# Inner weights behind the second rows on one queue, and the second half of the tap products behind both turns of rows

**Profiler page.** The page is one execution under the profiler, slowest core; times in us unless marked ns, Lnnn a source line. Parts: engine busy times, 40 slices in busy tenths (PEclk is TensorE's granted clock), DMA queues, the critical chain, the costliest instruction groups (busy, mean ns, idle before and its releaser), DMA issues.

```text
span 112.5 us, 2293 instructions; the slowest of 8 cores (110.7 to 112.5 us)
## 1 busy us (share of the span) xinstructions
PE 103.3 (92%) x848; PEld 92.5 (82%) x848; DVE 77.4 (69%) x229; ACT 54.9 (49%) x122; POOL 42.9 (38%) x78
## 2 busy tenths in 40 slices
PE   3999699999998999999998799999999979999991
PEld 3988589999997688878976598987689877889890
DVE  0059597746897999959177698977464747598871
ACT  0344418376899979313439267750262110395500
POOL 6337865689739330096824301020313004002200
PEclk9999967999999999999999999999999999999999
DMA  1815779940000000000000000000000000000001
GB/s 45 132 69 125 129 199 318 277 178 6 3 9 0 0 0 0 6 0 0 0 6 0 0 0 6 0 0 3 0 0 0 6 0 0 0 0 0 6 0 47
DMA packets 2365, 4.41 MB, mean 39 GB/s; under 512 B 537, under 2 KB 1329, under 8 KB 2226
## 3 DMA queue, kind: packets, MB, share of 16 engines
q1 hardware_dynamic: 1904, 4.03, 14.0%
q10 hardware_dynamic: 450, 0.23, 0.9%
HBM read 4.13 MB, written 0.13 MB: 38 GB/s over the span
## 4 chain that ended last, share of the span: by engine, by line
PE 57%; DVE 20%; ACT 7%; DMA 5%; POOL 4%; issue 4%; DVEq 0%
PE convA L1207 7%; PE convB L1207 6%; DMA x<-in_x 5%; PE stateEven L1311 4%; PE turnA L1207 3%; PE stateOdd L1573 3%; PE small L1238 3%; PE convC L1207 3%; POOL lr L374 3%; PE stateOdd L1311 2%; PE convC L1479 2%; PE turnB L1207 2%; DVE xs L1073 2%; DVE bst L1010 2%; DVE xc L1085 2%
## 5 line engine op out<-in xcount | busy, mean ns | idle before, releaser
L374 POOL TENSOR_TENSOR lr<-lv,minus_half 128x1 f32<-128x1 f32 (+1 forms) x10 | 7.5, 754 | 17.8 <-DVE lv L1012 15.2
L1319 PE MATMUL stateEven<-WxT 128*128 128x256 f32 x64 | 10.1, 295 | 0.0
L508 POOL TENSOR_SCALAR xc<-xc 128x512 f32<-128x512 f32 x4 | 2.5, 616 | 19.0 <-ACT xc L720 19.0
L1319 PE MATMUL stateEven<-ident 128*128 128x128 f32 x38 | 8.0, 383 | 1.7 <-POOL ident L369 1.7
L1319 PEld LDWEIGHTS stateEven<-ident 128*128 128x128 f32 x38 | 7.2, 288 | 1.8 <-POOL ident L369 1.7
L1319 PEld LDWEIGHTS stateEven<-WxT 128*128 128x128 f32 x64 | 8.5, 193 | 0.1
L791 DVE BATCH_NORM_STATS2 bst<-x 128x6 f32<-128x128 f32 x16 | 3.5, 278 | 6.9 <-DMA x<-in_x 6.9
L1085 DVE SCALAR_TENSOR_TENSOR xc<-xc,xs 128x512 f32<-128x512 f32 (+1 forms) x10 | 6.0, 619 | 0.8
L1573 PE MATMUL stateOdd<-wdn,xc 128*128 128x128 f32 x32 | 5.3, 294 | 0.2 <-DVE xc L1085 0.2
L485 POOL TENSOR_TENSOR M<-M,Sb 128x512 f32<-128x512 f32 x2 | 2.5, 1266 | 7.3 <-DVE M L953 7.3
L1311 PE MATMUL stateEven<-xs,h 128*128 128x256 f32 (+1 forms) x16 | 4.9, 398 | 0.2 <-DVE xs L931 0.2
(11 more groups left out here) (342 smaller groups left out, 298.6 us busy)
## 6 DMA issues: line engine op xcount, KB each, us to landing
x<-in_x SPq DMA_DIRECT2D x4, 256.0 KB, 5.4
gu_raw<-in_gu SPq DMA_DIRECT2D x1, 1024.0 KB, 12.6
wzbc<-in_wzbc SPq DMA_DIRECT2D x1, 640.0 KB, 10.0
wdn<-in_dn SPq DMA_DIRECT2D x1, 512.0 KB
attw<-in_att SPq DMA_DIRECT2D x1, 256.0 KB
y<-in_wx ACTq DMA_DIRECT2D x1, 128.0 KB
y<-in_wxt SPq DMA_DIRECT2D x1, 128.0 KB
conv_bias<-in_bias SPq DMA_DIRECT2D x1, 128.0 KB
```

Source lines behind the costliest of these rows:

```text
L374: pool.tensor_tensor(dst, src, minus_half[:, 0:n], ALU.pow).then_inc(done[1], 1)
L1319: pe.matmul(pZ[0][:, 0:rows.shape[1]], weights, rows, start=True, stop=True)
```

**Old kernel.**

| | before |
|---|---|
| time, median of 3 runs | 113.91 us (113.36 to 114.03) |
| the profiled execution's own time | 114.23 us |
| its span on the slowest core (core 0) | 112.5 us |
| spans of cores 0 to 7 | 112.5, 110.7, 110.8, 112.4, 111.9, 112.0, 112.2, 112.2 us |
| mean granted TensorE clock of cores 0 to 7 | 0.985, 1.0, 1.0, 0.985, 0.985, 0.985, 0.985, 0.985 |
| TensorE matmul busy | 103.3 us (92%) |
| VectorE, ScalarE, GpSimd busy | 77.4, 54.9, 42.9 us |
| TensorE in the chain that ended last | 57% |

**Reference program.**

```python
h = _rms(hidden, g_in)             # hidden: layernorm(x), x is (4, 512, 128)
proj = h @ W_in.T
x = proj[..., o1:o2]               # 256 inner channels
xt = jnp.transpose(x, (0, 2, 1))
xc = jax.lax.conv_general_dilated(xt, conv_w, (1,), [(D_CONV - 1, 0)],
         feature_group_count=D_INNER, ...)          # 4 taps for each channel
x = jax.nn.silu(jnp.transpose(xc + conv_b[None, :, None], (0, 2, 1)))
```

**Modification.** The inner weights `wx` (128 KB) are no longer issued by ScalarE beside the rows, but on SyncE's queue behind the second group of rows. The second half of the tap products goes behind the turns of both first groups on TensorE, and its rounding behind the rounding of the second group's rows on ScalarE. Three filler matmuls stand between the two turns, in place of one ahead of the first. VectorE normalizes all four tiles of the second group; GpSimd no longer does two of them.

```diff
@@ sync
             for g in range(2):
                 sp.dma_start(x[:, 4 * g:4 * g + 4, :], x_win[:, 4 * g:4 * g + 4, :]).then_inc(x_in[g], 16)
+            sp.dma_start(wx[:, :, :], wx_d).then_inc(wx_in, 16)
             sp.wait_ge(x_in[1], 16)
             sp.wait_ge(wx_in, 2 * 16)
@@ gpsimd
             power(lr[:, 4:8], lv[:, 4:8], 4, (ln_var, ln_rstd), 2)
-            pool.wait_ge(ln_rstd, 2)
-            for i in (6, 7):
-                ins = pool.tensor_scalar(h[:, i, :], x[:, i, :], mv[:, i, 0:1], lr[:, i:i + 1], ALU.subtract, ALU.mult)
-            ins.then_inc(h_pool, 1)
@@ scalar
             act.dma_start(cols[:, :], cols_d).then_inc(col_in, 16)
-            act.dma_start(wx[:, :, :], wx_d).then_inc(wx_in, 16)
             act.dma_start(win_dt[:, :], wdt_d).then_inc(wx_in, 16)
...
             rounded_taps(0)
-            rounded_taps(1)
             act.wait_ge(hT_psum, 1)
             copy(hP[:, HI, PAD, :], pT[0][:, :], h0_hi, col("gin"))
             rounded(1)
+            rounded_taps(1)
@@ vector
             normalize(0)
-            normalize(1, 2)
+            normalize(1)
@@ tensor
             def turn(g):
                 pe.wait_ge(h_ready, (1, 2, 3, 4)[g])
-                if g == 1:
-                    pe.wait_ge(h_pool, 1)
...
             scaled_taps(0).then_inc(wtap_made, 1)
-            pe.wait_ge(diag_pool, 1)
-            scaled_taps(1).then_inc(wtap_made, 1)
-            keep_busy(1, ident[:, :], ident[:, :])
             turn(0)
             pe.wait_ge(wm_made, 1)
             pe.matmul(pS[:, H:2 * H], win_dt[:, :], Wm[:, :], start=True, stop=True)
+            keep_busy(3, ident[:, :], ident[:, :])
             turn(1)
+            pe.wait_ge(diag_pool, 1)
+            scaled_taps(1).then_inc(wtap_made, 1)
```

More of the change, by code:

```diff
@@ L249, in hybrid_layer @@
             "diag_act diag_pool wxu_hi wxu_made wtap_made wtap_hi wtap_lo brow_made wm_psum wm_made wc_psum wc_hi wc_made wBC_hi wBC_made gu_hi gu_made db2_made gub_made")
-        h_pool = sem("h_pool")
         ln_var, ln_rstd, ln_shift, h_ready, hT_psum, hT_hi, hT_ready, own_var, own_rstd, res_coef, res_ready = sems(
```

**Forecast.** Bound by a chain of waits (rows' transfer, GpSimd's normalizing, TensorE to the first convolution) and by the clock drop; 0.97 - 0.37 - 0.2 = 0.4 us later, balanced by rows 0.2 to 0.4 us earlier: 114.0 us, range 112.5 to 115.1.

**Outcome.** Run time went down by 0.84%.

The kernel after takes 113.47 us (median of 20 executions, 111.97 to 121.43), the kernel before 113.89 us (median of 20, 113.36 to 114.43). The ratio of the compared executions is 0.9916, with a 95% interval of 0.9891 to 0.9942: 0.8% faster. Over the 18 other than those two the mean is 113.47 us, against 113.90 us of the 20 before: 0.4% less (0.0 to 0.8%). So 0.8% is at the upper side of what the change gives.

The account below looks back on a forecast made before the run.

Parts of the forecast that it names:

- The drop: Between 14 and 20 us the granted clock falls to 0.50 for some 3.5 us, costing about 1.5 us.
- the two cores without it: Two cores at clock 1.0, with spans of 110.7 and 110.8 us, separated from the others by the drop.
- the slowest core sets the time: Whole kernel: the clock was expected to fall on some core, and the slowest core to set the time.
- I expect the clock to fall on some core after it, a little earlier than today: After a new hole of about 1.3 us, between about 9.65 and 11 us, some core's clock falls.
- a new hole of 1.3 us ahead of the first turn: TensorE, where the moved taps stood: a hole of about 1.3 us opens between about 9.65 and 11 us.
- Its strongest way to the other side: Clock falls on no core, first convolution at full speed, kernel takes 112.5 us; faster by over 1% had 0.29.
- The balance of the way to the convolution: Way to the first convolution: 0.97 - 0.37 - 0.2 = 0.4 us later, balanced by the rows' earlier transfer.
- rows that land 0.2 to 0.4 us earlier: Rows' transfer, with only the first rows' half on its queue and without 128 KB beside it: 0.2 to 0.4 us earlier.
- VectorE in place of GpSimd: Normalizing before the second turn: all eight tiles end near 12.35 us, 0.44 us earlier than GpSimd.
- The moved taps: Between second turn and convolution: 0.97 us of TensorE work added, against a slack of 0.37 us.
- the fillers between the turns: Ahead of the second turn: new filler of about 0.75 us eats half of the 0.44 us won.

**Why the prediction missed.**

The forecast was 114.0 us, no change; measured were 113.47 us and a ratio of 0.9916, 0.8% less. By the means of 18 executions after and 20 before, 113.47 and 113.90 us, it is 0.4% less (0.0 to 0.8%), so the gain of the whole change is small and barely clear of noise. What moved beyond noise is how often TensorE's clock falls.

**The cause of the gain is TensorE's clock on the slowest core.** In 37 of 37 executions of the kernel before, the slowest core was one whose granted clock had fallen to 0.50 for some 3.5 us (mean clock 0.985 or less; called a drop here). Its 91 core executions with a drop had a mean span of 111.76 us, its 205 without one 110.29 us: a drop costs about 1.5 us. With eight cores and 31% each, at least one had it in each of the 37. In the kernel after, 16 of 144 core executions had a drop (11%), and 6 of 18 executions had none on any core; these 6 took 112.55 us on average, the other 12 took 113.93 us. That TensorE's hole of 1.0 us ahead of its second turn of rows (its transposes) started the early drop, the one at 14 to 18 us, is shown by filling it in the kernel before and changing nothing else: the share of core executions with a drop fell to 7% with three matmuls whose result isn't used and to 10% with seven turns, and the time to 0.9937 and 0.9930. With the hole shortened to 0.28 us, by VectorE normalizing the two tiles that GpSimd did, it was 13% (4 of 32).

**What was right.** The drop was found, its place, its price of 1.5 us, and that the two cores without it showed what there was to win. That the slowest core sets the time was right too. And at full clock the change does nothing: core executions without a drop have 110.40 us after and 110.29 us before.

**The step that failed.** "I expect the clock to fall on some core after it, a little earlier than today": a new hole of 1.3 us ahead of the first turn, where the moved tap products had stood, was to take the old one's place with the clock as well. It came, 1.30 us long on core 0 and 0.72 to 1.28 us on the others, but none of the eight profiled cores lost its clock after it. Five of eight profiled cores of the kernel before did, after a hole of 0.99 us. The early hole may not be harmless: with the change's three fillers between the turns taken out, one of eight profiled cores fell 1.3 us behind it, right behind a second hole of 0.29 us, and its convolution started 1.6 us late. In the kernel after, all drops together, the late ones at 62 to 67 us with them, come to 11%; how many of them are early is not on record beyond the one profile. The length of the longest hole was a bad measure of the danger. Why the later hole is worse isn't settled; what the traces show is that it is followed by a turn, tiny products and one more wait of about 0.2 us ahead of the convolution, and the early one by fillers and the moved taps in a row (TensorE busy 0.82 of the microsecond from 14 to 15 us before, 1.00 after). That this is the reason was only argued.

The Trainium skill, TensorE: Matmul & The Clock Gate, Part 1, describes a monitor whose windows run freely, not in step with the kernel. The traces fit that: in the kernel before the drop came on five cores and not on the other three after the same hole of 0.98 to 0.99 us, and in a profiled execution with only the inner weights' transfer moved to SyncE's queue on none. So such a hole doesn't bring a drop every time, it gives each core a chance of one, and with eight cores a share of 0.31 or of 0.11 decides. The prediction treated it as yes or no: a drop on "some core" is likely at either share (12 of 18 executions of the kernel after still had one), and it did not ask how often the kernel would have none. Its strongest way to the other side, no drop on any core and 112.5 us, is what a third of the executions did.

**The balance of the way to the convolution came near in sum, by luck: its terms were wrong and cancelled.** It was forecast as 0.4 us later, cancelled by rows that land 0.2 to 0.4 us earlier. Measured from first turn to first convolution it is 3.89 us before and 4.04 us after, 0.15 later. VectorE in place of GpSimd wins 0.68 us (forecast 0.44): VectorE's eight tiles end 2.37 us after they begin, and the second turn starts 1.25 us behind the first, not 1.96. The moved taps cost 3.68 - 3.21 = 0.47 us (forecast 0.97 - 0.37 = 0.6), and the fillers between the turns 4.04 - 3.68 = 0.36 us (forecast as about half of 0.44). The earlier rows were not found: with the inner weights' transfer alone moved behind the rows, the time was 1.0015 of the kernel before (0.9971 to 1.0058), and the core executions without a drop had 110.31 us, against 110.29.

So two of the change's parts, the moved taps and the fillers, bring nothing at full clock and cost the 0.47 and the 0.36 us. VectorE normalizing all tiles, with nothing else changed, brought 0.9885 (0.9827 to 0.9943), in four executions. The larger part of that is not the clock but the shorter way: without a drop its core executions have 109.49 us, 0.8 less than the kernel before and 0.9 less than the whole change. The whole change without its fillers is alike, with 109.77 us; 18% of its core executions still had a drop, and nine of its ten executions one on some core. Only filling the hole, with matmuls or with turns, shows the clock's part by itself, as it leaves the way no shorter than it was.

**What to carry to other kernels.**

When some cores show a mean granted clock just under the others', compare their spans first: the difference is what the drop costs. With a drop in three of ten core executions the slowest of eight cores paid it in each of 37 executions. Look at the last hole of TensorE before the drop, and try three fillers in it before anything is reordered: here they left the way to the convolution as long as it was, because the engine waits there anyway. Judge such a change by the share of core executions with a drop, over many executions, and by the span of those without one; a single profile can show either kernel at its best or its worst.

**What was not expected of the hardware.**

After a hole of 0.99 us in TensorE's work the clock fell to 0.50 on five of eight profiled cores, 1.1 to 2.2 us behind the hole's end, for some 3.5 us; with the hole filled it fell there on none of eight. Turns kept the clock as well as matmuls of the same length (8 of 80 core executions with a drop against 5 of 72). The Trainium skill, TensorE: Matmul & The Clock Gate, Part 4, has it that a transpose does not count as busy in the same way; for holding the clock over such a hole, no difference was seen here. A second place, at 62 to 67 us, behind turns, tiny products and waits of 0.5 to 0.7 us, saw the clock fall on one of eight profiled cores before and on one after. It is the same in both kernels, and bounds what is left to win. A third place showed once, at 30 to 35 us, on one core of the kernel with VectorE normalizing alone.
